# Delta inputs on 8 cores: rows normed one step sooner, the decays' series on GpSimd, the last group's key and query norm in the scan

## Chip, cores and metric

One Trainium2 chip, 8 cores (NeuronCore v2 class), one launch. The time is device microseconds of the slowest core, and the figure that is compared is the median over several executions. The engines are named as in the profile: PE (TensorE), DVE (VectorE), ACT (ScalarE), POOL (GpSimd), SP (the queue that issues DMAs).

## What is computed

Two batches of 2048 rows of 128 columns go through six layers: a top-1 mixture of experts, attention, the mixture again, a routed top-2 mixture (`_L1_ffn_ref`), a gated delta rule (`_L1_attn_ref`) and the routed mixture once more. The change lies in the delta rule's inputs and in the first part of its scan. Cut to that:

```python
h = _rmsnorm(_layernorm(x, ln1_g, ln1_b), rms_in_w)
q = _causal_conv_silu(h @ Wq, conv_q_w); k = _causal_conv_silu(h @ Wk, conv_k_w)
v = _causal_conv_silu(h @ Wv, conv_v_w)
q = _l2norm(q) * Kd ** (-0.5); k = _l2norm(k)
g = -jnp.exp(A_log) * jax.nn.softplus(h @ Wa + dt_bias)
beta = jax.nn.sigmoid(h @ Wb)
o = _gated_delta_rule(q, k, v, g, beta)      # S = S*exp(g); S += k (v - k S) beta; o = q S
```

There are 4 heads with 32 key and 64 value columns, the convolution has 4 taps, and `_l2norm` divides each head's 32 columns by the root of their sum of squares.

## The kernel before, in words

Each core has one batch's 2048 rows, turned so that its own 512 stand last: 16 tiles of 128 rows, 4 groups of 4 tiles. Only the last group needs queries and gates. The program is a sequence of stages, each a block in which every engine has its own written-out order of instructions, with semaphores between them and a barrier at the end. Nothing is scheduled by a planner.

`delta_inputs` (L1853) is the stage in question. The routed mixture ahead of it leaves the second half's rows (tiles 8 to 15, groups 2 and 3) unfinished: each tile still gets two expert outputs, which POOL gathers from DRAM (`Back.gpsimd`, L1184, two indirect DMAs a tile) and DVE adds with two SCALAR_TENSOR_TENSOR instructions (`Back.vector`, L1192 and L1194, a "combine"). The gathered rows lie in the buffer of M.k, into which the normed keys of the groups come later.

For a group of rows, in order of data:
- DVE takes statistics (`row_stats`, L1762, L1765), POOL makes the first root r12 of 4 columns (`first_norm`, L2073 and L2074, a power of -0.5), DVE norms the rows into y (`rows_of`, L2011, L2015, L2016).
- ACT squares y with a sum (L2211), POOL makes the second root r3 (`second_norm`, L2080, L2081), ACT scales y into h (L2119).
- PE turns h (L2235), ACT copies it into hT (L2125), PE projects it on keys, values and, for the last two groups, queries (L2247), on the gate (L2253, last group) and on a and b (L2258). ACT copies every projection twice: times the first tap into acc (L2137) and plain into cv (L2139).
- DVE convolves with the other three taps (`convolve`, L1941, three instructions a projection), ACT takes a tanh (L2147), DVE multiplies (`silu`, L1951).
- PE turns the results back (`naturals`, L2272 to L2275), ACT squares the keys and queries (L2169, L2170), DVE sums each head's 32 columns (`sums`, L1967), POOL makes roots of 16 or, with queries, 32 columns (`deviations`, L1771, L1773, L2061), and DVE multiplies keys and queries by them (`norm`, L1976). ACT copies the values (L2175). `naturals(g)` waits until `norm(g - 1)` has read its bank.

DVE goes through steps 0 to 3, one a group. A step copies the group's a and b (L1985), prepares the convolution's edge for the next group (`halo`), convolves, does `sums` of the group before, silu and gates, and `norm` of the group before. Ahead of steps 1 and 2 stands `finish`: the four combines of a group, its statistics, a wait for r12 and `rows_of`. So group 2's rows are made between steps 0 and 1, group 3's between steps 1 and 2.

After step 3 come the decays g (`Decays`). DVE computes z = a + dt_bias and s = u / (u + 2) of u = exp(-|z|), then a series of seven terms for the softplus: `vector_second`, L1809 to L1817, 19 dependent instructions on 64 columns, and beta. PE sums g over the rows in three products (L1849), ACT takes their exponentials (L1843), DVE finishes with `vector_last` (L1824 to L1829). The last group's roots and norm stand between.

`delta_scan` (L2306) follows. For each of 16 chunks (tiles) POOL makes kb = k times beta (L2546) and gL (L2551), for the last four also qg (L2549); PE turns k and kb (L2871), sums gL (L2877) and forms products (L2889); ACT copies and takes exponentials (L2618, L2629); DVE writes Lt (`lower`, L2731), which needs POOL's chunk one later, since PE takes that first. Between `lower(3)` and `lower(7)` DVE clears buffers (L2821). SP sends Lt's blocks out and loads them as sc_L_blocks, the first half after chunk 7, and DVE begins to invert them (L2467, L2477).

## Time and profile before

| | |
|---|---|
| median of 3 executions (lowest, highest) | 824.2 us (816.72, 831.52) |
| profiled execution | 824.25 us |
| its span on the slowest core, core 1 | 822.5 us |
| spans of the other cores | 807.9 to 812.8 us |
| busy on that core: PE, DVE, ACT, POOL | 580.1, 494.8, 376.4, 302.0 us |
| inputs stage on core 1, POOL's first memset to DVE's last instruction | 465.44 to 575.64 us |

The profile is of one execution on core 1, and all its times are microseconds from that span's start. A timeline gives one row per run of equal instructions; in brackets stand the idle time of the engine ahead of it and what ended it. The groups count all instructions of a line. "PEclk" is the granted clock of PE as a share of 2.4 GHz. An instruction with two waits names the last.

### The profile page before, as it was taken

Reading aid. Unit: us, or ns where it says so; the run is one execution under the profiler, and the core shown is the slowest. Engines: PE = TensorE matmul, PEld = TensorE weight load, DVE = VectorE, ACT = ScalarE, POOL = GpSimd, SP = SyncE. Lnnn points to the kernel's source line nnn. Section 1 sums busy time; section 2 is a strip of 40 time slices with the busy share of each in tenths; the row PEclk is TensorE's granted clock in tenths of the full one; section 3 lists DMA queues with packets and bytes.
Section 4 is the critical chain, followed back from the end, with each engine's and each line's share of the span. In section 5 each row is a group of like instructions: output and inputs, shape, how many; then the busy total and the mean of one; then the engine's idle time right before and its main releaser. Section 6 shows DMA issues by size and latency. Waiting matters only on the chain. (4 is left out here: it accounts for less than half of the span.)

```text
span 822.5 us, 12489 instructions; the slowest of 8 cores (807.9 to 822.5 us)
## 1 busy us (share of the span) xinstructions
PE 580.1 (71%) x3974; PEld 454.9 (55%) x3974; DVE 494.8 (60%) x1294; ACT 376.4 (46%) x941; POOL 302.0 (37%) x400
## 2 busy tenths in 40 slices
PE   0795789999779452979999363352872499954797
PEld 0674578888666431668888322232330177843575
DVE  3699666777568862334545737667559333454586
ACT  1274567667337200334555253462338343414874
POOL 1375211100068653230032372234643883033530
PEclk9997999999959655789999755575777699985898
DMA  3380010100000002111221010000021412024121
GB/s 91 82 234 15 2 27 27 39 2 0 2 4 3 0 34 65 38 61 49 69 75 46 27 42 4 0 1 0 14 49 41 94 57 47 3 76 129 27 49 41
DMA packets 63826, 34.27 MB, mean 42 GB/s; under 512 B 29450, under 2 KB 59538, under 8 KB 63506
## 3 DMA queue, kind: packets, MB, share of 16 engines
q1 hardware_dynamic: 59172, 28.46, 13.3%
q0 software_dynamic: 2048, 4.20, 1.8%
q10 hardware_dynamic: 2544, 0.83, 0.4%
q8 instruction: 34, 0.56, 0.3%
q14 instruction: 28, 0.23, 0.1%
HBM read 21.88 MB, written 11.58 MB: 41 GB/s over the span
## 5 line engine op out<-in xcount | busy, mean ns | idle before, releaser
L621 DVE TENSOR_TENSOR attn_pTl<-psum,expert_parts 128x512 fp32r<-128x512 f32 x64 | 42.3, 683 | 29.4 <-ACT expert_parts L724 29.4
L1184 POOL DMA_INDIRECT gd_k<-slot_out,kept_slot x32 | 31.8, 995 | 70.6 <-DMA slot_out<-moe_y 44.4
L724 ACT ACTIVATE expert_parts<-psum 128x512 fp32r<-128x512 f32 x64 | 37.2, 601 | 27.7 <-PE psum L793 26.8
L714 ACT ACTIVATE gd_k<-psum,attn_neg_bias 128x512 f32<-128x512 f32 x64 | 43.2, 687 | 14.0 <-DVE attn_neg_bias L615 14.0
L1407 DVE TENSOR_TENSOR moe_hl<-psum,moe_hh 128x512 fp32r<-128x512 f32 x46 | 31.7, 689 | 26.8 <-ACT moe_hh L1590 20.3
L1503 POOL DMA_INDIRECT slot_rows<-gd_k,kept_slot x32 | 31.0, 968 | 44.7 <-DVE moe_y L1416 29.6
L1701 PE MATMUL psum<-expert_parts,moe_hh 128*128 x184 | 45.8, 326 | 0.6 <-DVE moe_hl L1407 0.6
L1590 ACT ACTIVATE moe_hh<-psum 128x512 fp32r<-128x512 f32 x46 | 27.5, 597 | 37.3 <-PE psum L1689 34.8
L611 DVE TENSOR_REDUCE attn_chunk_max<-psum 128x1 f32<-128x512 f32 x64 | 41.1, 679 | 1.1 <-PE psum L76 1.1
L481 ACT ACTIVATE mix_side<-psum,mix_coef 128x128 f32<-128x128 f32 x128 | 36.4, 372 | 11.6 <-PE psum L76 11.6
L1703 PE MATMUL psum<-expert_parts,moe_hl 128*128 x184 | 41.3, 225 | 0.0
L1689 PE MATMUL psum<-ident,moe_hf 128*128 128x128 f32 x184 | 31.0, 294 | 12.6 <-ACT moe_hf L1582 10.9
L793 PE MATMUL psum<-ident,gd_k 128*128 128x128 f32 x256 | 37.6, 277 | 3.1 <-DVE attn_pTl L621 2.7
L3031 PE MATMUL psum<-sc_gL,gd_masks 128*128 128x512 f32 (+1 forms) x52 | 22.8, 571 | 22.2 <-DMA T_blocks<-sc_L_blocks 22.2
L793 PEld LDWEIGHTS psum<-ident,gd_k 128*128 128x128 f32 x256 | 31.0, 142 | 11.2 <-issue 5.3
L1701 PEld LDWEIGHTS psum<-expert_parts,moe_hh 128*128 128x128 f32 x184 | 35.5, 193 | 2.8 <-issue 0.8
L1703 PEld LDWEIGHTS psum<-expert_parts,moe_hl 128*128 128x128 f32 x184 | 35.9, 195 | 2.0
L76 PE MATMUL psum<-expert_parts,attn_vh 128*128 128x256 f32 x128 | 36.8, 287 | 0.0
L1113 POOL TENSOR_TENSOR expert_parts<-attn_staged,expert_parts 128x512 fp32r<-128x512 f32 x8 | 10.3, 1291 | 68.9 <-ACT expert_parts L1107 68.9
L76 PE MATMUL psum<-attn_pTl,attn_vh 128*128 128x256 f32 x128 | 35.5, 277 | 0.0
L1582 ACT ACTIVATE moe_hf<-psum 128x512 f32<-128x512 f32 x46 | 27.5, 599 | 17.2 <-PE psum L1673 13.7
L397 DVE SCALAR_TENSOR_TENSOR X<-psum,mix_coef,X 128x128 f32<-128x128 f32 x128 | 34.8, 340 | 1.1 <-PE psum L76 0.9
(462 smaller groups left out, 1926.5 us busy)
## 6 DMA issues: line engine op xcount, KB each, us to landing
slot_rows<-mix_nothing SPq DMA_DIRECT2D x2, 1472.0 KB, 11.0
slot_out<-moe_y SPq DMA_DIRECT2D x46, 64.0 KB
moe_xs<-slot_rows SPq DMA_DIRECT2D x10, 256.0 KB
attn_staged<-in_L_ffn_w_dram SPq DMA_DIRECT2D x8, 256.0 KB, 3.0
gd_expert_w<-in_L_ffn_w_dram SPq DMA_DIRECT2D x2, 1024.0 KB, 7.1
gd_expert_w<-in_L_ffn_w_dram SPq DMA_DIRECT2D x8, 256.0 KB, 6.9
ffn_coef_rows<-coef_scratch SPq DMA_DIRECT2D x8, 256.0 KB, 5.0
X<-in_x_dram SPq DMA_DIRECT2D x4, 256.0 KB, 7.2
```

The lines of the kernel that those rows point to most:

```text
L76: ins = pe_nc.tensor.matmul(out, a, b, start=(start and n == 0), stop=(stop and n == 2), skip_group_check=skip)
L397: ins = nc.vector.scalar_tensor_tensor(x, out(k, e), weight(g * GT + k, e), x, ALU.mult, ALU.add)
L481: nc.scalar.activation(side[:, k, e - E // 2, :], out(k, e), ACT.Copy, scale=weight(t, e))\
L611: ins = nc.vector.tensor_reduce(cmax[:, c:c + 1], psum[:, c, :], AX.X, ALU.max)
L621: nc.vector.tensor_tensor(turned(pTl, i, c), four(TB[c % 2]), turned(pTh, i, c).bitcast(F32), ALU.subtract)\
L714: nc.scalar.activation(prob[:, c * 512:(c + 1) * 512], psum[:, c, :], ACT.Exp, bias=nbias[:, i % 2:i % 2 + 1], scale=SCALE, accum_out=rsum ...
L724: nc.scalar.activation(turned(pTh, i, c), four(TB[c % 2]), ACT.Copy).then_inc(ph_ready, 1)
L793: ins = nc.tensor.transpose(psum[:, TB[c % 2], k * P:(k + 1) * P], prob[:, cols], ident[:])
L1184: self.nc.gpsimd.indirect_dma_start(self.gathered[:, t, k, :], None, self.A["slot_out"][h], bass.IndirectOffsetOnAxis(ap=self.kept.slot[:, ...
L1407: v.tensor_tensor(hl[:, n % 2, :], psum[:, TURN[n % 2], :], hh[:, n % 2, :].bitcast(F32), ALU.subtract)\
L1701: mm(psum[:, Y[n % 2], 0:2 * D], hh[:, n % 2, rows], parts.all[:, bass.ds(cols, 2 * D)], start=(c == 0), stop=(c == FC - 1), skip_group_ch ...
L1703: ins = mm(psum[:, Y[n % 2], 0:D], hl[:, n % 2, rows], parts.all[:, bass.ds(cols, D)], start=False, stop=(c == FC - 1), skip_group_check=True)
```

## The change

It has three parts.

**Rows one step sooner.** `finish` is split. Three combines of group 2 stand ahead of step 0, the fourth and the statistics inside step 0 after the convolution of the first two projections, and `rows_of(2)` behind the first two silus. For group 3 the same is done in step 1, with `rows_of(3)` behind the third projection's convolution and ahead of all silus. `rows_of` waits for r12 itself. On POOL the first norm of group 2 stands after six pairs of gathers, and the last two pairs behind it. `deviations(0)` stays ahead of `first_norm(3)`.

**The decays.** `vector_first` with beta moves to the start of DVE's step 3, ACT's three functions to the start of its step 3. The series leaves DVE: `Decays.gpsimd` has 21 linked POOL instructions on 64 columns, ahead of `deviations(2)`. PE's sums stand ahead of `naturals(3)` and go to one bank with one signal; ACT's exponentials follow its step 3.

**The last group's norm.** In the stage, DVE copies the last group's keys and queries unnormed (L2056, L2058) and sums their squares into M.last_sums (L2060). In the scan POOL takes the roots in four instructions of 8 columns, one ahead of each of chunks 3 to 6 (`last_lengths`, L2617 to L2622), and DVE multiplies keys and queries (two instructions on 512 columns) after `lower(7)`. POOL waits for these ahead of chunk 12. Three memsets on DVE at the scan's start set constants.

```diff
+        v.tensor_tensor(s2[:], s_[:], s_[:], ALU.mult).then_inc(self.series_ready, 1)
+        dve.wait_ge(self.act_ready, 3)
+        ch.link(v.tensor_scalar(M.beta[:], self.tmp[:], 0.5, 0.5, ALU.mult, ALU.add))
+    def gpsimd(self, pool, link):
+        pool.wait_ge(self.series_ready, 1)
+        link(g_.tensor_scalar(po[:], s2[:], 1.0 / 17, 1.0 / 15, ALU.mult, ALU.add))
...
+            link(g_.tensor_tensor(po[:], po[:], s2[:], ALU.mult))
+            link(g_.tensor_scalar(po[:], po[:], 1.0 / k, None, ALU.add))
...
+                    if g == LAST:
+                        dve.wait_ge(ab_done, GROUPS)
+                        decays.vector_first(dve, chain)
                     if ahead:
                         halo(g + 1, 1 - par)
                     convolve(g, par, (0, 1))
+                    if g + 2 <= LAST:
+                        combine(g + 2, 3, GT)
+                        new_stats(g + 2)
                     if prev:
                         sums(g - 1)
                     convolve(g, par, range(2, CONVOLVED[g]))
+                    if g >= 1 and g + 2 <= LAST:
+                        rows_of(g + 2)
                     silu(g, par, 0)
                     silu(g, par, 1)
                     if own(g):
                         gates(g)
+                    if g == 0:
+                        rows_of(2)
...
-                decays.vector_first(dve, chain)
-                sums(GROUPS - 1)
-                decays.vector_second(dve, chain)
-                norm(GROUPS - 1)
                 decays.vector_last(dve, chain)
+                dve.wait_ge(nat_ready, GROUPS)
+                v.tensor_copy(M.k[:, LAST * GT:, :].rearrange("p t k -> p (t k)"), psum[:, NAT + 1, :]).then_inc(k_copied, 1)
...
-                for g in range(GROUPS):
+                for g in range(GROUPS - 1):
+                    if g == LAST - 1:
+                        decays.gpsimd(pool, link)
                     deviations(g, first=(g == 0))
...
+                    g_.tensor_tensor(factors[:, part], lengths[:, part], powers[:, part], ALU.pow).then_inc(length_steps, 1)
...
+                dve.wait_ge(factors_ready, 1)
+                for n, t in enumerate((M.q[:], M.k[:, TILES - GT:, :])):
```

The order on three places, as built. DVE from the first convolution of step 0 to the start of step 1, before (the L1192 and L1194 rows come four times; in_acc is the convolution, in_th the silu, X the rows, in_y the normed rows; names without the buffer's number):

```order
L1941 SCALAR_TENSOR_TENSOR in_acc<-in_cv,gd_convw,in_acc 128x512 x9
L1951 SCALAR_TENSOR_TENSOR in_th<-in_th,in_acc 128x512 x3
L1192 SCALAR_TENSOR_TENSOR X<-gd_k,kept_weights,X 128x128
L1194 SCALAR_TENSOR_TENSOR X<-gd_k,kept_weights,X 128x128
...
L1762 BN_STATS in_stats<-X 128x6 x4
L1765 BN_AGGR mean_var<-in_stats 128x2 x4
L2011 TENSOR_SCALAR in_y<-X,mean_var,in_r 128x128 x4
L2015 TENSOR_TENSOR in_y<-in_y,gd_ln1g 128x512
L2016 TENSOR_TENSOR in_y<-in_y,gd_ln1b 128x512
L1985 COPY gd_ab<-psum 128x32
```

and in the changed kernel, over step 0 alone:

```order
L1948 SCALAR_TENSOR_TENSOR in_acc<-in_cv,gd_convw,in_acc 128x512 x6
L1192 SCALAR_TENSOR_TENSOR X<-gd_k,kept_weights,X 128x128
L1194 SCALAR_TENSOR_TENSOR X<-gd_k,kept_weights,X 128x128
L1762 BN_STATS in_stats<-X 128x6 x4
L1765 BN_AGGR mean_var<-in_stats 128x2 x4
L1948 SCALAR_TENSOR_TENSOR in_acc<-in_cv,gd_convw,in_acc 128x512 x3
L1958 SCALAR_TENSOR_TENSOR in_th<-in_th,in_acc 128x512 x2
L2029 TENSOR_SCALAR in_y<-X,mean_var,in_r 128x128 x4
L2033 TENSOR_TENSOR in_y<-in_y,gd_ln1g 128x512
L2034 TENSOR_TENSOR in_y<-in_y,gd_ln1b 128x512
L1958 SCALAR_TENSOR_TENSOR in_th<-in_th,in_acc 128x512
```

The rows of group 2 have moved from behind the third silu into the step, and three of four combines ahead of it.

POOL between the roots of group 1 and of group 2, before:

```order
L1771 TENSOR_SCALAR in_rq<-in_ss 128x16
L1773 TENSOR_TENSOR in_rqt<-in_rq,in_nh 128x16
L2061 TENSOR_TENSOR in_rq<-in_rqt,in_fac 128x16
L1771 TENSOR_SCALAR in_rq<-in_ss 128x32
L1773 TENSOR_TENSOR in_rqt<-in_rq,in_nh 128x32
L2061 TENSOR_TENSOR in_rq<-in_rqt,in_fac 128x32
```

and in the changed kernel (in_poly is the series, gd_g the decays; its second and third rows come seven times in all):

```order
L1812 TENSOR_SCALAR in_poly<-in_s 128x64
L1814 TENSOR_TENSOR in_poly<-in_poly,in_s 128x64
L1815 TENSOR_SCALAR in_poly<-in_poly 128x64
...
L1816 TENSOR_TENSOR in_poly<-in_poly,in_s 128x64
L1817 TENSOR_SCALAR in_poly<-in_poly 128x64
L1818 TENSOR_SCALAR in_z<-in_z 128x64
L1819 TENSOR_TENSOR in_poly<-in_poly,in_z 128x64
L1821 TENSOR_TENSOR in_poly<-in_poly,in_expA 128x64
L1822 TENSOR_SCALAR gd_g<-in_poly 128x64
L1771 TENSOR_SCALAR in_rq<-in_ss 128x16
L1773 TENSOR_TENSOR in_rqt<-in_rq,in_nh 128x16
L2082 TENSOR_TENSOR in_rq<-in_rqt,in_fac 128x16
```

The series of 21 instructions, which ends in gd_g, now stands ahead of the last `deviations` of the stage, and the roots of 32 columns are gone.

POOL in the scan, changed kernel, from chunk 2 to chunk 3 and the root ahead of chunk 4:

```order
L2579 TENSOR_TENSOR sc_kb<-gd_k,gd_beta 128x128
L2584 TENSOR_TENSOR sc_gL<-gd_masks,gd_g 128x512
L2617 TENSOR_SCALAR sc_lengths<-gd_last_sums 128x32
L2619 TENSOR_TENSOR sc_factors<-sc_lengths,sc_powers 128x8
L2579 TENSOR_TENSOR sc_kb<-gd_k,gd_beta 128x128
L2584 TENSOR_TENSOR sc_gL<-gd_masks,gd_g 128x512
L2619 TENSOR_TENSOR sc_factors<-sc_lengths,sc_powers 128x8
```

Before, only the sc_kb and sc_gL rows stood here; a root of 8 columns has come ahead of each of four chunks.

## Rows read from the trace of the kernel before

**Rows 1.** DVE's timeline, inputs stage: start, us, engine, line, operation [idle <-releaser].
```profile
484.79 0.19 DVE L1985 COPY gd_ab<-psum 128x32 f32<-128x32 f32 x1 [12.28 <-PE psum L2258]
...
496.80 0.69 DVE L1951 SCALAR_TENSOR_TENSOR in_th<-in_th,in_acc 128x512 f32<-128x512 f32 x1 [1.63 <-ACT in_th L2147]
...
502.86 1.11 DVE L2011 TENSOR_SCALAR in_y<-X,mean_var,in_r 128x128 f32<-128x128 f32 x4 [1.44 <-POOL in_r L2074]
...
505.81 4.06 DVE L1941 SCALAR_TENSOR_TENSOR in_acc<-in_cv,gd_convw,in_acc 128x512 f32<-128x512 f32 x6
...
517.74 1.29 DVE L1951 SCALAR_TENSOR_TENSOR in_th<-in_th,in_acc 128x512 f32<-128x512 f32 x2 [4.18 <-ACT in_th L2147]
...
548.13 0.18 DVE L1985 COPY gd_ab<-psum 128x32 f32<-128x32 f32 x1
...
559.16 1.29 DVE L1951 SCALAR_TENSOR_TENSOR in_th<-in_th,in_acc 128x512 f32<-128x512 f32 x2
```

**Rows 2.** ACT's timeline, same stage.
```profile
505.46 0.31 ACT L2211 ACTIVATE in_sg<-in_y 128x128 f32<-128x128 f32 x1 [8.69 <-DVE in_y L2016]
...
508.84 1.28 ACT L2119 ACTIVATE in_h<-in_y,in_r 128x128 f32<-128x128 f32 x4 [2.11 <-POOL in_r L2081]
...
511.39 0.69 ACT L2125 ACTIVATE in_hT<-psum,gd_rmsw 128x512 f32<-128x512 f32 x1 [0.79 <-PE psum L2235]
...
536.44 0.69 ACT L2125 ACTIVATE in_hT<-psum,gd_rmsw 128x512 f32<-128x512 f32 x1 [0.79 <-PE psum L2235]
```

**Rows 3.** POOL's timeline, same stage.
```profile
501.79 1.03 POOL L2074 TENSOR_TENSOR in_r<-in_ve,in_power 128x4 f32<-128x4 f32 x1
...
511.41 0.64 POOL L1771 TENSOR_SCALAR in_rq<-in_ss 128x16 f32<-128x16 f32 x1 [2.66 <-DVE in_ss L1967]
...
512.13 3.39 POOL L1773 TENSOR_TENSOR in_rqt<-in_rq,in_nh 128x16 f32<-128x16 f32 x1
...
557.03 1.10 POOL L2061 TENSOR_TENSOR in_rq<-in_rqt,in_fac 128x16 f32<-128x16 f32 x1
...
567.33 0.22 POOL L1771 TENSOR_SCALAR in_rq<-in_ss 128x32 f32<-128x32 f32 x1 [9.20 <-DVE in_ss L1967]
...
567.63 5.43 POOL L1773 TENSOR_TENSOR in_rqt<-in_rq,in_nh 128x32 f32<-128x32 f32 x1
```

**Rows 4.** DVE's timeline, the stage's tail.
```profile
560.97 0.21 DVE L1797 TENSOR_TENSOR in_z<-gd_ab,gd_dtb 128x64 f32<-128x64 f32 x1
...
563.07 0.23 DVE L1804 TENSOR_TENSOR in_s<-in_s 128x64 f32<-128x64 f32 x1
...
566.02 1.22 DVE L1967 TENSOR_REDUCE in_ss<-in_sq 128x32 f32<-128x1024 f32 x1 [2.73 <-ACT in_sq L2170]
...
575.34 0.30 DVE L1829 TENSOR_TENSOR gd_dec<-gd_dec,gd_keep 128x1 f32<-128x1 f32 x3
```

**Rows 5.** ACT's timeline, the stage's tail.
```profile
564.84 0.60 ACT L2169 ACTIVATE in_sq<-psum 128x512 f32<-128x512 f32 x1 [2.63 <-PE psum L2275]
```

**Rows 6.** POOL's groups by form: line, operation, shapes, count | busy us, mean ns | idle before.
```profile
L2477 POOL TENSOR_TENSOR sc_T_blocks<-sc_T_blocks,sc_outer 128x60 f32<-128x60 f32 x2 | 0.7, 326 | 0.2
...
L1184 POOL DMA_INDIRECT gd_k<-slot_out,kept_slot x32 | 31.8, 995 | 70.6 <-DMA slot_out<-moe_y 44.4 <-DVE moe_y L1416 19.9 <-issue 6.2
```

**Rows 7.** Timelines of POOL, DVE and PE in the scan's first chunks.
```profile
588.85 0.40 POOL L2546 TENSOR_TENSOR sc_kb<-gd_k,gd_beta 128x128 f32<-128x128 f32 x1 [0.27 <-PE psum L2877]
...
599.79 0.69 DVE L2731 TENSOR_TENSOR sc_Lt<-psum,sc_decays 128x512 f32<-128x512 f32 x1 [1.84 <-PE psum L2889]
...
607.04 0.19 DVE L2467 TENSOR_TENSOR sc_outer<-sc_L_blocks,sc_T_blocks 128x31 f32<-128x31 f32 x1 [6.56 <-DMA sc_L_blocks<-L_blocks]
...
594.47 1.91 PE L2877 MATMUL psum<-sc_gL,gd_masks 128*128 128x512 f32 x2
...
597.53 1.76 PE L2877 MATMUL psum<-sc_gL,gd_masks 128*128 128x512 f32 x2
```

**Rows 8.** Window 593 to 598: length, busy us, granted clock (PEclk), DMA share, GB/s.
```profile
593.00:598.00 5.00, 4.75 (x23) 2.70 (x24) 4.24 (x6) 1.80 (x4) 2.66 (x4) 0.50 0.20 31
```

More of the change, by code:

```diff
@@ L1841, in scalar_last @@
         for n, dst in enumerate((self.M.gam, self.M.kap, self.tot)):
-            act.wait_ge(self.pe_ready, n + 1)
-            self.nc.scalar.activation(self.flat(dst), self.psum[:, n, 0:NQ], ACT.Exp).then_inc(self.tot_ready, 1)
+            if n == 0:
+                act.wait_ge(self.pe_ready, 1)
+            self.nc.scalar.activation(self.flat(dst), self.psum[:, 0, n * NQ:(n + 1) * NQ], ACT.Exp).then_inc(self.tot_ready, 1)
     def tensor_sums(self, pe):
@@ L2016, in rows_of, with combine, new_stats @@
                     v.tensor_tensor(rows, rows, tiles4(M.ln1b[:]), ALU.add).then_inc(y_ready, 1)
-                def finish(g):
-                    for t in range((g - 2) * GT, (g - 1) * GT):
+                def combine(g, first, last):
+                    for t in range((g - 2) * GT + first, (g - 2) * GT + last):
                         back.vector(dve, chain, 1, t)
+                def new_stats(g):
                     dve.wait_ge(back.kept.combined, (g + 1) * GT)
@@ L2180, in step @@
                 def step(g, par, prev=True, ahead=2, older=True):
+                    if g == LAST:
+                        decays.scalar_first(act)
                     if prev:
@@ L2223, in _ @@
                     step(g, g % 2, prev=(g >= 1), ahead=min(2, GROUPS - 1 - g), older=(g >= 2))
-                decays.scalar_first(act)
-                squares(GROUPS - 1)
+                decays.scalar_last(act)
+                act.wait_ge(nat_ready, GROUPS)
+                act.wait_ge(ss2_ready, GROUPS - 1)
+                a_.activation(sq2[:, 0, :], psum[:, NAT, :], ACT.Square).then_inc(q_squared, 1)
+                act.wait_ge(k_copied, 1)
+                a_.activation(sq2[:, 1, :], psum[:, NAT + 1, :], ACT.Square).then_inc(sq2_ready, 1)
                 values(GROUPS - 1)
-                decays.scalar_last(act)
             @block.tensor
@@ L2334, in delta_scan @@
         ss, rt, r = (sb(n, [P, OWN_TILES, H]) for n in ("square_sums", "square_means", "roots"))
+        lengths, powers, factors, scales = (sb(n, [P, 2 * GT * H]) for n in ("lengths", "powers", "factors", "scales"))
+        factors_set, length_steps, factors_ready, last_normed = (
+            sem(n) for n in ("factors_set", "length_steps", "factors_ready", "last_normed"))
         Dl = sb("delta", [P, 2, VAL])
@@ L2575, in causal, with last_lengths @@
                                      base=0, channel_multiplier=-1).then_inc(caus_ready, 1)
+                def last_lengths(n):
+                    pool.wait_ge(factors_set, 3)
+                    part = slice(8 * n, 8 * n + 8)
+                    if n == 0:
+                        g_.tensor_scalar(lengths[:], M.last_sums[:], 0.25, RMS_EPS, ALU.mult, ALU.add).then_inc(length_steps, 1)
+                        pool.wait_ge(length_steps, 1)
+                    g_.tensor_tensor(factors[:, part], lengths[:, part], powers[:, part], ALU.pow).then_inc(length_steps, 1)
+                    if n == 3:
+                        pool.wait_ge(length_steps, 5)
+                        g_.tensor_tensor(factors[:], factors[:], scales[:], ALU.mult).then_inc(factors_ready, 1)
                 decay_sums(0)
@@ L2579, in _ @@
                 for c in range(2, TILES + 1):
+                    if 3 <= c < 7:
+                        last_lengths(c - 3)
+                    if c == TILES - GT:
+                        pool.wait_ge(last_normed, 2)
                     if c < TILES:
@@ L2810, in norm @@
                     v.tensor_tensor(o, o, r[:, n].unsqueeze(2).to_broadcast([P, H, VD]), ALU.mult).then_inc(o2_ready, 1)
+                for t, value in ((powers[:], -0.5), (scales[:, 0:GT * H], 0.5 * float(KD) ** -0.5), (scales[:, GT * H:], 0.5)):
+                    v.memset(t, value).then_inc(factors_set, 1)
                 v.memset(TB[:], 0.0).then_inc(eye_zero, 1)
@@ L2822, in _ @@
                     lower(RING - 5 + n)
+                dve.wait_ge(factors_ready, 1)
+                for n, t in enumerate((M.q[:], M.k[:, TILES - GT:, :])):
+                    t = t.rearrange("p t (h k) -> p (t h) k", k=KD)
+                    v.tensor_tensor(t, t, factors[:, n * 16:(n + 1) * 16].unsqueeze(2).to_broadcast([P, GT * H, KD]), ALU.mult)\
+                        .then_inc(last_normed, 1)
                 dve.wait_ge(L_loaded, 16)
```

54 lines of the change are left out of this document (29 added, 25 removed).

## The prediction

> **What bounds the kernel now.** I read the table of cores first: the slowest core's span is 822.5 us in an execution of 824.25 us, so 1.75 us lie around the span; the median of the three runs is 824.2 us, the same time. I then followed the timelines of DVE, ACT and POOL through the inputs stage (465.4 to 576.5 us), because the change lies there and in the first chunks of the scan that follows.
>
> The reader should see a chain that goes round several engines and hardly overlaps. At 502.86 us DVE begins to norm the third group's rows [rows 1]. ACT, idle for 8.69 us, starts on them at 505.46, waits 2.11 us for POOL's second root, scales at 508.84, and turns the group at 511.39; the fourth group is turned at 536.44, 25.05 us later [rows 2]. In each such step DVE waits 4.18 us for ACT's tanh [rows 1]. The last step, from 548.13 to 560.45, has no gap on DVE: six convolution instructions take 4.06 us, and so on [rows 1]. Then comes a tail: the transposes are seen by ACT at 564.84, DVE's reduction starts at 566.02, POOL takes 5.43 us for 32 columns of roots, and DVE ends at 575.64 [rows 3, 4, 5].
>
> **Rows sooner, first step.** Four combines and the statistics took 3.93 us between 497.49 and 502.86, less the wait of 1.44 [rows 1]; I count a combine as 0.65, the statistics as 1.3. Three combines now stand ahead of step 0, where DVE is idle for 12.28 us [rows 1]: free. They need POOL's first three pairs of gathers. The fourth combine and the statistics lie inside step 0, which had a wait of 1.63 us ahead of its last silu [rows 1]. I let rows_of(2) start when both silus are done, at 495.2; it takes 2.6 us (502.86 to ACT's 505.46), so y is there at 497.75 in place of 505.46. ACT squares (1.27 us, 505.46 to 508.84 less 2.11), to 499.0. POOL has the statistics at 491.4 and its root by 493.4, then issues the last four gathers at 1.0 us [rows 6] and 0.27 between: 498.4, in time for the second root. Done 501.0, scaled from 501.1. That is 7.75 us before 508.84, and the third group is turned at 503.65.
>
> **Second step.** DVE leaves step 0 at 498.4 (before 497.49), does three combines, copy and halo to 500.85, six convolutions to 504.9, combine and statistics to 506.9, sums(0) to 507.6. Now comes the new wait. rows_of(3) needs POOL's first_norm(3), which stands behind deviations(0): 0.64 + 3.39 + 0.22 and gaps is 4.4 us [rows 3], to 512.1, and two instructions of 0.2 and 1.03 us [rows 3] bring 513.45. DVE finishes its third convolution (2.3 us: it was done at 517.74 - 4.18, and the sums at 511.3, rows 1 and 3) at 509.9 and then waits 3.5 us; behind the waiting instruction stand silu(1, 0..2), norm(0) and so PE's naturals(1). rows_of(3) ends at 516.05, the silus at 518.0, norm(0) at 518.6. ACT and POOL need 4.6 us from y to the scaled rows (505.46 to 508.84 plus 1.28, rows 2): 520.65. PE has naturals(1) first, 518.7 to 521.5, then turns the fourth group; ACT's row that was at 536.44 comes at 522.7: 13.7 us sooner. Of the 7.9 us that combine, statistics and rows took in each step, nearly twice 7 are won. The third step then runs as before (ACT is what DVE waits for, 4.18 us), so step 3 starts at 548.13 - 13.65 = 534.5.
>
> **Last step and series.** In step 3 DVE first does vector_first and beta: 560.97 to 563.30 [rows 4] is 2.3 us, with beta 2.6. It had no gap, so all of it is on DVE's path: the silus end at 534.5 + 12.3 + 2.6 + 0.2 = 549.6. The series itself leaves DVE and becomes 21 linked POOL instructions on 64 columns, from 537.0. Alone each takes about 0.3 us (0.326 us for 60 columns, rows 6) and 0.08 between them: 8.0 us. But POOL is not alone. The same kind of instruction takes 0.64 us for 16 columns while DVE convolves and 0.22 us for 32 columns while DVE idles, and once 1.10 [rows 3]; the times fit a POOL instruction that gets in only where one of DVE's ends, each 4.06 / 6 = 0.68 us. So I count one per DVE instruction: six, then two beside the reduction, six, two with the first silus, three beside the gates (0.3 us each), two with the last silus: 21 at 549.6, which is 12.6 us in place of 8.0. The Trainium skill's page "SBUF — State Buffer", section "Who interferes with whom", says that a DVE instruction with two SBUF inputs contends with a GpSimd instruction that reads SBUF, and whoever comes second is blocked; convolution and silu have two such inputs, the gates one. By that rule the stretch is as I count it, and the trace agrees (0.64 against 0.22 us).
>
> The ends: 545 (nothing is held up) and, if each instruction misses every second opening, 12 are done at 549.6 and nine more cost 3.4 us, 553.0. Then POOL does deviations(2), 16 columns, 3.7 us with DVE idle: 553.3. DVE waits 3.7 us for it with norm(2) behind; PE's naturals(3) wait for norm(2): 554.0. From there ACT sees them 3.87 us later (560.97 to 564.84, rows 4 and 5): 557.8. PE's sums and ACT's exponentials start at 549.6 and lie under it. Left at the end are a copy of k, a copy of q and a reduction on DVE, 0.6 + 0.6 + 1.22 [rows 4], with ACT's two squares (0.60) between: 560.3. The stage ended at 575.64. **Gain 15.3 us**, of which 13.65 come from the rows; the tail gives only 1.7, since the series on POOL and deviations(2) behind it take what the move of the last norm sets free.
>
> **The scan's part.** POOL gets four root instructions of 8 columns, one on 32 columns ahead and one behind. The price of 8 columns is not in the trace: 4 cost 1.03 and 32 cost 5.43, so 1.65 on the line between them; 16 at 3.39 is the upper bound [rows 3]. So 7.6 us (up to 14.5) go between chunks 3 and 6, where POOL's rhythm is 1.66 us a chunk with 0.27 idle [rows 7]. What covers it: DVE's memsets held up chunks 3 to 8 until 599.79. Chunk 3 came at 588.85 - 4 x 1.66 = 582.2. With the roots POOL has chunk 8 ready at 597.8, on the old clock, and DVE's lower(7) comes at 599.3 if PE is quick. PE was granted 0.50 of its clock (1.2 GHz) in 593 to 598, where one chunk's sums started 3.06 us after the other's [rows 7, 8]. If the gaps that the roots open let PE sink to that level from the start, it needs 3.06 us a chunk throughout and lower(7) comes at 604: +4.3. I take +1.8. The two late multiplications on DVE, 1.3 us, lie in its idle 6.56 us ahead of 607.04 [rows 7]; if the factors came after 605 they would show.
>
> All later work moves with it: 824.25 - 15.3 + 1.8 = 810.75; PE sits idle 6 to 8 us less ahead of each projection, for which I take off another 0.7: **810.0 us**, a ratio of 0.983.
>
> **Rivals.** *The series runs undisturbed.* For it: the 1.10 us row is one of few, and no DVE row gets longer. Then POOL is done with the series at 545 and with the roots by 549.8, DVE no longer waits, the stage ends 3.8 us sooner: 806.2. The Trainium skill's "GPSIMD Engine Reference", section "Engine selection", advises VectorE for elementwise work and calls GpSimd about twice as slow on two inputs; by it, from DVE's 0.23 [rows 4], an instruction would be some 0.45, an estimate, and the series 3 us longer than undisturbed: between this rival and my forecast.
> *POOL and PE both late.* Series until 553.0 (+3.4) and PE at its lower level through chunks 3 to 8 (+2.5 over my value): 815.9. For it: the granted clock of 0.50 already seen; against: POOL's tensor_tensor rows mostly got in at the first opening.
> *Slower than before: a small POOL instruction has a price of its own, whatever its columns.* Place: series and last_lengths. If 1.10 us [rows 3] is what each of the 21 costs even with DVE idle, they take 21 x 1.18 = 24.8 us, +12.2; if 8 columns cost what 16 did, 3.39, the scan loses 7 more: 829.2. It decides from 0.92 us an instruction (with the roots at 3.39). Against it: 60 columns took 0.326 us.
>
> **How the numbers follow.** Forecast 0.50, undisturbed series 0.22, both late 0.24, slower 0.04. The range 802 to 819 takes in the first three with some 3 us for the spread of runs (816.7 to 831.5 before). 2% is about what a measurement of this kernel can tell from no change; it lies at 807.7 below. The undisturbed series is under it three times in four, my forecast three times in ten, the others hardly: faster 0.34, same 0.64, slower 0.02 (840.7 is beyond even the last rival).
>
> **What would show it.** Right: ACT's hT rows about 25 us apart become 19; DVE's third rows_of waits some 3.5 us for POOL's L2095; the ab copies of steps 0 and 3 some 50 us apart where they are 63.3; the series 12 to 13 us on POOL with durations of 0.5 to 0.7; DVE waiting about 4 us for in_rq ahead of norm(2); the stage (POOL's first memset to DVE's last instruction) 95 us long where it was 110; POOL's 8-column roots near 1.65. Wrong: series instructions of 0.3 us throughout, or of 1.1; a wait of DVE for factors_ready; chunk 8 of the scan over 3 us later from the scan's start; combines waiting for gathers.

## The result

The changed kernel takes 806.4 us, the median of six runs (805.0 to 808.2); the kernel before had 822.3 beside it. The ratio is 0.983, with a 95% interval of 0.980 to 0.986: 16 us less. Timed again later, on another chip, the ratio was 0.979 (0.973 to 0.984).

The profiled executions are 824.25 and 806.63 us, 17.6 apart, and for the slowest core (core 1 in both) nearly all of it lies between four marks: DVE's copy of `ab` in step 0, the same copy in step 3, DVE's last instruction of the stage, and DVE's first outer product in the scan.

| core 1, us | before | after | saved |
|---|---|---|---|
| start to copy of ab, step 0 | 484.79 | 483.46 | 1.33 |
| from there to the copy of ab, step 3 | 63.34 | 48.31 | 15.03 |
| from there to DVE's last instruction | 27.51 | 26.90 | 0.61 |
| POOL's first kb to the first outer product | 30.55 | 30.09 | 0.46 |
| all the rest | | | 0.2 |

The first row is no gain of the change: POOL's first memset of the stage came 1.33 us sooner too (464.11 against 465.44), and from there to the copy it is 19.35 us in both.

DVE's timeline of the changed kernel in the inputs stage, core 1, at the places of [rows 1] and [rows 4]:

```profile
483.46 0.19 DVE L1992 COPY gd_ab<-psum 128x32 f32<-128x32 f32 x1 [2.75 <-PE psum L2287]
...
493.32 1.11 DVE L2029 TENSOR_SCALAR in_y<-X,mean_var,in_r 128x128 f32<-128x128 f32 x4
...
511.32 1.12 DVE L2029 TENSOR_SCALAR in_y<-X,mean_var,in_r 128x128 f32<-128x128 f32 x4 [3.67 <-POOL in_r L2095]
...
526.42 1.29 DVE L1958 SCALAR_TENSOR_TENSOR in_th<-in_th,in_acc 128x512 f32<-128x512 f32 x2 [2.84 <-ACT in_th L2171]
...
531.77 0.18 DVE L1992 COPY gd_ab<-psum 128x32 f32<-128x32 f32 x1
...
534.47 4.25 DVE L1948 SCALAR_TENSOR_TENSOR in_acc<-in_cv,gd_convw,in_acc 128x512 f32<-128x512 f32 x6
...
543.34 1.45 DVE L1958 SCALAR_TENSOR_TENSOR in_th<-in_th,in_acc 128x512 f32<-128x512 f32 x2
...
551.62 0.69 DVE L1983 TENSOR_TENSOR gd_k<-psum,in_rq 128x512 f32<-128x512 f32 x1 [4.31 <-POOL in_rq L2082]
...
557.45 1.22 DVE L2060 TENSOR_REDUCE gd_last_sums<-in_sq 128x32 f32<-128x1024 f32 x1
```

The copies of ab are 48.3 us apart. The third group's rows start at 493.32, inside step 0 and without a wait; the fourth's stand in step 1 behind a wait of 3.67 us for POOL. The convolution of six instructions takes 4.25 us where it took 4.06, two silus 1.45 where they took 1.29. The new wait of the last step is 4.31 us, for in_rq. ACT's timeline, at the places of [rows 2] and [rows 5]:

```profile
501.99 0.69 ACT L2149 ACTIVATE in_hT<-psum,gd_rmsw 128x512 f32<-128x512 f32 x1 [0.79 <-PE psum L2264]
...
520.08 0.69 ACT L2149 ACTIVATE in_hT<-psum,gd_rmsw 128x512 f32<-128x512 f32 x1 [0.26 <-PE psum L2264]
...
556.09 0.60 ACT L2253 ACTIVATE in_sq<-psum 128x512 f32<-128x512 f32 x1 [6.01 <-PE psum L2304]
```

The third and the fourth group are turned 18.1 us apart in place of 25.05. POOL's timeline, as in [rows 3]:

```profile
510.28 1.01 POOL L2095 TENSOR_TENSOR in_r<-in_ve,in_power 128x4 f32<-128x4 f32 x1
...
534.41 0.25 POOL L1812 TENSOR_SCALAR in_poly<-in_s 128x64 f32<-128x64 f32 x1 [8.55 <-DVE in_s L1804]
534.75 0.65 POOL L1814 TENSOR_TENSOR in_poly<-in_poly,in_s 128x64 f32<-128x64 f32 x1
535.48 0.71 POOL L1815 TENSOR_SCALAR in_poly<-in_poly 128x64 f32<-128x64 f32 x1
536.27 0.51 POOL L1814 TENSOR_TENSOR in_poly<-in_poly,in_s 128x64 f32<-128x64 f32 x1
536.87 0.70 POOL L1815 TENSOR_SCALAR in_poly<-in_poly 128x64 f32<-128x64 f32 x1
...
547.55 0.44 POOL L1822 TENSOR_SCALAR gd_g<-in_poly 128x64 f32<-128x64 f32 x1
...
548.35 2.93 POOL L1773 TENSOR_TENSOR in_rqt<-in_rq,in_nh 128x16 f32<-128x16 f32 x1
...
564.92 1.65 POOL L2619 TENSOR_TENSOR sc_factors<-sc_lengths,sc_powers 128x8 f32<-128x8 f32 x1
```

The series runs from 534.41 to 547.99: 21 instructions in 13.6 us. The middle rows show its rhythm: a pair starts every 1.4 us, or one instruction for each of DVE's of 0.7 us. `deviations(2)` stands behind it and ends at 551.58, which is what DVE waits for. The scan, as in [rows 7] and [rows 8], POOL and DVE, then windows of 5 us (length, busy us of PE, PEld, DVE, ACT and POOL, granted clock):

```profile
578.43 0.40 POOL L2579 TENSOR_TENSOR sc_kb<-gd_k,gd_beta 128x128 f32<-128x128 f32 x1
...
580.04 0.40 POOL L2579 TENSOR_TENSOR sc_kb<-gd_k,gd_beta 128x128 f32<-128x128 f32 x1 [0.21 <-PE psum L2935]
...
582.34 0.69 DVE L2782 TENSOR_TENSOR sc_Lt<-psum,sc_decays 128x512 f32<-128x512 f32 x1 [0.63 <-PE psum L2947]
...
583.57 0.68 DVE L2879 TENSOR_TENSOR gd_k<-gd_k,sc_factors 128x512 f32<-128x512 f32 x1
589.62 0.19 DVE L2500 TENSOR_TENSOR sc_outer<-sc_L_blocks,sc_T_blocks 128x31 f32<-128x31 f32 x1 [5.37 <-DMA sc_L_blocks<-L_blocks]
```

```profile
565.00:570.00 5.00, 3.51 (x25) 1.37 (x24) 1.62 (x3) 1.96 (x4) 5.00 (x6) 1.00 0.17 26
570.00:575.00 5.00, 3.48 (x20) 1.30 (x20) 3.90 (x4) 1.37 (x3) 5.00 (x5) 1.00 0.00 0
575.00:580.00 5.00, 3.72 (x29) 1.65 (x29) 4.03 (x5) 1.97 (x5) 4.75 (x8) 1.00 0.18 30
580.00:585.00 5.00, 4.85 (x36) 2.27 (x36) 3.62 (x6) 2.94 (x6) 4.20 (x6) 1.00 0.26 41
```

DVE's last `lower` of the first eight chunks comes at 582.34, 22.8 us after POOL's first kb (559.53); before it was 23.3. PE's granted clock is 1.00 (2.4 GHz) throughout, where [rows 8] had 0.50.

Of the experiments below, e4, e6, e7 and e8 were first timed on a chip on which several cores showed a mean clock of 0.82 or less in most executions, where others have 0.84 to 0.85, so of these four only the stage lengths are used and not the times (813.2, 823.4, 820.2 and 827.3 us), and e4 and e8 were timed again.

### The profile page after: what moved, and what is told of

Its sections match the earlier page's. It is cut to its first block and busy times, and to the rows that moved or that the text cites. A ratio compares the mean times of both kernels' runs of the same rounds, so it can differ in the third digit from the quotient of the medians.

```text
span 804.5 us, 12498 instructions; the slowest of 8 cores (790.6 to 804.5 us)
## 1 busy us (share of the span) xinstructions
PE 579.1 (72%) x3974; PEld 453.7 (56%) x3974; DVE 490.5 (61%) x1280; ACT 376.3 (47%) x941; POOL 313.9 (39%) x424
## 5 line engine op out<-in xcount | busy, mean ns | idle before, releaser
L1590 ACT ACTIVATE moe_hh<-psum 128x512 fp32r<-128x512 f32 x46 | 27.5, 598 | 35.8 <-PE psum L1689 32.7
L481 ACT ACTIVATE mix_side<-psum,mix_coef 128x128 f32<-128x128 f32 x128 | 36.3, 372 | 13.4 <-PE psum L76 13.4
L1689 PE MATMUL psum<-ident,moe_hf 128*128 128x128 f32 x184 | 31.0, 294 | 12.6 <-ACT moe_hf L1582 11.8
L1582 ACT ACTIVATE moe_hf<-psum 128x512 f32<-128x512 f32 x46 | 27.6, 600 | 18.9 <-PE psum L1673 14.0
```

What stands on the lines that cost most here:

```text
L481: nc.scalar.activation(side[:, k, e - E // 2, :], out(k, e), ACT.Copy, scale=weight(t, e))\
```

## Experiments

The stage lengths below are taken from DVE's and POOL's timelines by the marks of the table, as the median of the eight cores. Where nothing was changed the second and third columns agree within 0.3 us. The first, among kernels with the same order up to step 3, lies between 46.8 and 48.4, because one of its steps has two lengths (see the last section): in e8b five of the eight cores had the short one, in e1, e6 and e7 four, in the changed kernel two. A time of the whole program is known to 4 or 5 us, so the experiments are read by stages and only checked by times.

```
kernel                  ab 0 to 3  ab 3 to end  kb to outer   us      ratio (95%)
before                    60.7       27.5         30.1       822.3
changed                   48.3       26.8         30.1       806.4   0.983 (0.980-0.986)
changed, second timing    48.3       26.7         30.0       807.5   0.979 (0.973-0.984)
e1 rows only              47.7       27.5         30.1       808.1   0.986 (0.980-0.992)
e2 root first             44.9       26.8         29.9       803.1   0.977 (0.973-0.981)
e3 deviations between     48.4       23.0         29.9       804.4   0.980 (0.976-0.983)
e5 series on DVE          48.3       26.5         30.0       805.5   0.979 (0.975-0.982)
e6 DVE idle               47.6       30.8         29.8       -
e7 no roots               47.7       26.8         29.3       -
e8b last norm in stage    46.8       34.1         29.3       813.7   0.991 (0.987-0.994)
e4b both orders           44.9       23.0         30.0       802.5   0.973 (0.969-0.978)
e9 tail more              45.2       21.4         30.1       798.0   0.968 (0.964-0.973)
```

**e1, the rows alone.** The kernel before with `finish` split, `rows_of` moved and POOL's gathers reordered, exactly as in the diff; the rest untouched.

> The kernel before with the first edit alone: the second half's rows normed one step sooner; series, last norm and scan as before. My theory from the two traces: the rows give nearly all. From the copy of ab in step 0 to that in step 3 it is 63.34 us before and 48.31 us after, 15.0 us less, while from step 3's copy to the end of DVE's stage it is 27.51 and 26.90 us, and the scan gained 0.5. So rows only: 48.3 us between the copies, a time of 807 to 808 us, 14 to 15.5 us under before. Rival (the terms of my prediction): rows 13.65, and the rest of the change worth what is missing to the 16 us measured, so 808.6 or more, with 49.7 us between the copies. Second rival: the three edits work only together (the series on DVE and the 5.43 us root hold the tail, which then shows): gain under 11 us.

Measured: 47.7 us between the copies (48.55 on core 1), 27.5 from there to the end, as before, 808.1 us and a ratio of 0.986. The rows alone give 13.4 us (821.5 in that call); the other two edits together give 0.7 us in the stage, and in the time an amount that these runs can't tell from zero. By the marks (48.55 on core 1 against 48.3 and 49.7) the first theory holds, though its time came out at the rival's edge; that the three edits need each other is ruled out. The median of 47.7 is no gain over the changed kernel's 48.3: it is four cores with the short step 2, and the other four have 48.4 to 48.6.

**e8 and e8b, the third edit taken back.**

```diff
-                for g in range(GROUPS - 1):
+                for g in range(GROUPS):
                     if g == LAST - 1:
                         decays.gpsimd(pool, link)
...
+                sums(LAST)
+                norm(LAST)
```

> The changed kernel with the third edit taken back: the last group's sums, its 32-column root on POOL and its norm are in the inputs stage again, the scan has no roots; the series stays on POOL. My theory: behind the reduction stand 6.1 us of POOL and two multiplications of 1.3 us, less the copies of 1.3: from step 3's copy to the end 33.2 us in place of 26.9; the scan stays at 30.0; time 812.5, 6.3 us over the changed kernel, and slower than rows alone (808), since before the series lay under that root and cost nothing. Rival: the scan gives back 1.8 us, so 810.8. Second rival (the tail gives only 1.7 in all, so its parts are worth little each): under 3 us over the changed kernel.

> The third edit taken back, timed again on another chip, as the first timing was disturbed while its stage was clear: 34.0 us from step 3's copy of ab to the end of the stage (26.8 in the changed kernel), 29.3 us in the scan's first part (30.1). Theory: what these two say in sum, 6.4 us over the changed kernel, ratio to the kernel before 0.989 to 0.992 and so no better than rows alone (0.986). Rival: the first timing's ratio of 1.003 is the truth, the time is as before, and the three edits are worth nothing unless the last norm moves.

Measured in both: 34.0 and 34.1 us from the copy to the end, 29.3 in the scan's first part; in the second 813.7 us and 0.991, as the sum of the two says. The rival of e8b is out. That e8b is slower than the rows alone is shown by the stage; the intervals of the two ratios overlap. POOL's timeline of e8b's stage, core 1, shows why the parts look so unlike their sum:

```profile
549.34 0.44 POOL L1822 TENSOR_SCALAR gd_g<-in_poly 128x64 f32<-128x64 f32 x1
549.86 0.20 POOL L1771 TENSOR_SCALAR in_rq<-in_ss 128x16 f32<-128x16 f32 x1
550.15 2.93 POOL L1773 TENSOR_TENSOR in_rqt<-in_rq,in_nh 128x16 f32<-128x16 f32 x1
560.14 0.22 POOL L1771 TENSOR_SCALAR in_rq<-in_ss 128x32 f32<-128x32 f32 x1 [6.76 <-DVE in_ss L1974]
560.44 5.43 POOL L1773 TENSOR_TENSOR in_rqt<-in_rq,in_nh 128x32 f32<-128x32 f32 x1
```

Before, the series stood on DVE (567.16 to 571.88) under that 5.43 us root [rows 3] and cost nothing, and `vector_first` under PE's transposes. The second edit alone brings `vector_first` and the wait for `deviations(2)` onto the path: 34.1 against 27.5 with rows only, 6.6 us *slower*. The third takes out 7.3 in the stage and pays 0.7 in the scan (30.0 against 29.3, see e7). Each of the two is large; together they are 0.7 us in the stage. The scan's 29.3 us without roots is less than the 30.1 of the kernel before and of e1, which have none either; the section on the scan comes back to that.

**e5, the second edit taken back.** The 19 instructions of the series on DVE behind `vector_first`, in step 3.

```diff
+        for k in (13, 11, 9, 7, 5, 3, 1):
+            ch.link(v.tensor_tensor(po[:], po[:], s2[:], ALU.mult))
+            ch.link(v.tensor_scalar(po[:], po[:], 1.0 / k, None, ALU.add))
...
-                    if g == LAST - 1:
-                        decays.gpsimd(pool, link)
```

> The changed kernel with the second edit taken back: the series of 19 instructions on DVE, right behind the seven of vector_first at the head of step 3, none on POOL. My theory: 4.7 us (567.16 to 571.88 before, alone on DVE) come on DVE's path, but the wait for in_rq (4.31 us) goes, since deviations(2) is not held up by the series, and DVE's convolution and silus lose what POOL's instructions made them longer (4.25 to 4.06, 1.45 to 1.29, about 0.7 in all): time as the changed kernel within 0.7 us. Rival (the series' move pays, as it takes 4.7 us off DVE): 3 to 5 us slower than the changed kernel. Second rival: faster by over 1 us, as POOL free of the series lets something else start sooner.

Measured: 26.5 us, 0.3 under the changed kernel; 805.5 us. 4.7 us more on DVE's path and nothing lost. POOL's `deviations(2)` (here 539.32 to 544.49, the copy at 527.23) is done long before DVE comes for it. So once the last norm is in the scan, it makes no difference where the series runs, as long as `deviations(2)` stands behind it: what POOL takes off DVE comes back as DVE's wait. The rival, 3 to 5 us slower, is out.

**e6, the series with DVE idle.** DVE waits for g_ready behind `vector_first`.

> The changed kernel, with DVE held in step 3 behind vector_first until the series on POOL has written g. This measures the disputed cost by itself. My theory (the series instructions wait for the ends of DVE's two-input instructions): with DVE idle no series instruction is longer than 0.45 us, with gaps 0.43 us each, 21 take 9.0 us where 13.6 were; the six convolution instructions go back from 4.25 to 4.06 us; DVE no longer waits for in_rq; from step 3's copy to the end 26.9 + 8.7 - 4.3 - 0.7 = 30.6 us. Rival (a small GpSimd instruction has a price of its own of 0.6 to 0.7 us): 21 take 13.6 us as before, 36 us from the copy to the end.

POOL's and DVE's timelines, core 1:

```profile
532.60 0.25 POOL L1812 TENSOR_SCALAR in_poly<-in_s 128x64 f32<-128x64 f32 x1 [8.56 <-DVE in_s L1804]
532.93 0.32 POOL L1814 TENSOR_TENSOR in_poly<-in_poly,in_s 128x64 f32<-128x64 f32 x1
533.33 0.39 POOL L1815 TENSOR_SCALAR in_poly<-in_poly 128x64 f32<-128x64 f32 x1
...
541.06 0.44 POOL L1822 TENSOR_SCALAR gd_g<-in_poly 128x64 f32<-128x64 f32 x1
...
541.60 4.06 DVE L1948 SCALAR_TENSOR_TENSOR in_acc<-in_cv,gd_convw,in_acc 128x512 f32<-128x512 f32 x6 [8.99 <-issue]
```

Alone, a product takes 0.32 us and a sum 0.37 to 0.39, the whole series 8.9 us (532.60 to 541.50). Beside DVE's convolution the same two took 0.51 to 0.65 and 0.70, and the series 13.6. The six convolution instructions went back from 4.25 to 4.06. From the copy to the end it is 30.8 us, 30.6 expected. That a small POOL instruction has a high price of its own is refuted; both engines pay when they meet, POOL 4.7 us and DVE under 1.

**e7, no roots in the scan.** `last_lengths` left out; the last group's keys and queries are multiplied by the constant 0.5 instead of their roots' factors.

> The changed kernel without last_lengths: POOL's four 8-column roots and its two multiplications in the scan are left out, the last group's keys and queries are scaled by a constant in their place. My theory now: DVE's memsets and lower() set the pace there, the roots lie under them: from POOL's first kb to DVE's first outer product, 30.04 us in the mean over the cores, stays within 0.3 us, and the time within 1 us of the changed kernel. Rival (the term of my prediction): the roots cost 1.8 us, so 28.2 us and a time of 804.5; three cores of the kernel before, the ones with 28.2 to 29.4 us, speak for it.

Measured: 29.3 us in the median (29.24 to 29.54 over the cores), 0.7 under the 30.0 to 30.1 with the roots. Cores 4 and 5, the only two with a mean clock above 0.82, have 29.46 and 29.54, so 0.5 to 0.7. Neither theory has it: the roots are not free and do not cost 1.8. e8b, which has no roots either, shows the same 29.3. Of some 7.1 us put on POOL (four of 1.65, and 0.22 and 0.25), 0.7 is seen.

**e2, the root ahead of deviations(0).**

```diff
+                    if g == 0:
+                        first_norm(3)
                     deviations(g, first=(g == 0))
                     if g == 0:
-                        first_norm(3)
                         second_norm(3)
```

> The changed kernel with one POOL order turned: first_norm(3) ahead of deviations(0). DVE's wait of 3.67 us for the fourth group's root, ahead of rows_of(3) in step 1, should be gone. My theory: behind it stand silu(1, 0..2), norm(0), PE's naturals(1) and with them the fourth group's turn, so the time falls by the wait: between the copies of ab of steps 0 and 3 44.8 us in place of 48.3, 803 us, 3.3 us under the changed kernel. Rival: the wait only moves, to norm(0) on in_rq (deviations(0) now ends 1.2 us later) or to ACT's tanh in step 2 (2.84 us twice there, longer then): a gain under 1 us.

Measured: 44.9 us between the copies (45.27 on core 1) and 803.1 us. DVE's timeline of step 1, core 1:

```profile
507.01 1.11 DVE L2029 TENSOR_SCALAR in_y<-X,mean_var,in_r 128x128 f32<-128x128 f32 x4
...
511.32 0.69 DVE L1958 SCALAR_TENSOR_TENSOR in_th<-in_th,in_acc 128x512 f32<-128x512 f32 x1 [0.52 <-ACT in_th L2172]
```

The wait of 3.67 us is gone. In its place stands one of 0.52 for ACT's tanh, so step 1 is 3.1 us shorter (14.74 against 17.87), and the rival, a gain under 1 us, is out.

**e3, deviations(2) within the series.** Behind k = 9 of the series `deviations(2)` is issued; in the tail `tensor_sums` stands behind PE's transposes, ACT's squares ahead of `scalar_last`, and DVE's copies ahead of `vector_last`.

> The changed kernel with deviations(2) put between the seventh and the eighth of the 21 series instructions, and behind norm(2) the order turned: PE's naturals(3) ahead of the decays' sums, ACT's squares ahead of the exponentials, DVE's copies ahead of vector_last. My theory: DVE's wait of 4.31 us for in_rq ahead of norm(2) is what the series costs; without it naturals(3) start at 548.0 in place of 552.4, the reduction ends near 554.3, and vector_last, 1.2 us, follows: stage 3.0 us shorter, 803.4 us. The series ends at 551.0 in place of 548.0. Rival: 16 columns of root beside DVE's convolution and silus take longer than 3.39 us and put the series' end behind 553, PE's sums and ACT's exponentials then end the stage: gain under 1 us, or none.

Measured: 23.0 us from the copy to the end, 3.8 less, more than the 3.0 expected; 804.4 us. POOL and DVE, core 1:

```profile
537.82 0.58 POOL L1771 TENSOR_SCALAR in_rq<-in_ss 128x16 f32<-128x16 f32 x1 [0.51 <-POOL in_poly L1815]
538.49 3.30 POOL L1773 TENSOR_TENSOR in_rqt<-in_rq,in_nh 128x16 f32<-128x16 f32 x1
541.87 1.07 POOL L2084 TENSOR_TENSOR in_rq<-in_rqt,in_fac 128x16 f32<-128x16 f32 x1
...
546.42 0.37 POOL L1815 TENSOR_SCALAR in_poly<-in_poly 128x64 f32<-128x64 f32 x1
...
548.98 0.44 POOL L1824 TENSOR_SCALAR gd_g<-in_poly 128x64 f32<-128x64 f32 x1
...
545.22 0.68 DVE L1985 TENSOR_TENSOR gd_k<-psum,in_rq 128x512 f32<-128x512 f32 x1
549.68 0.69 DVE L2057 COPY gd_k<-psum 128x512 f32<-128x512 f32 x1 [3.78 <-PE psum L2307]
```

`norm(2)` at 545.22 starts with no wait, and the series ends at 549.42 under PE's transposes. The run changes the place of `deviations(2)` and the order of the tail together; what each is worth was not run apart. It is 3.5 us shorter than e5, which has the series on DVE and the tail as in the changed kernel; the series on DVE with the tail turned was not run.

**e4 and e4b, both orders,** and **e9, more in the tail** (below: PE's part; the last five POOL instructions of the series, not six as the expectation has it, become four on DVE in `vector_series_end`, ahead of the copies).

> Both turned orders in one kernel: first_norm(3) ahead of deviations(0), and deviations(2) within the series with the tail's order turned. My theory: the two waits are apart on one path, so their gains add: 45.3 us between the copies of ab of steps 0 and 3 (48.3 in the changed kernel), 23.0 us from there to DVE's last instruction of the stage (26.9), 6.9 us under the changed kernel, 799.5 us. Rival: all cores share memory in the last part of the program, so what a core wins ahead is partly lost there (contention, all arrive together): under 4 us, 802.5 or more.

> The changed kernel once more, on the same chip and among the same runs as the next two, as the base to compare them with: 806.4 us, ratio to the kernel before 0.981 to 0.983; 48.3 us between the copies of ab of steps 0 and 3, 26.9 from there to the end of the stage, 30.0 from POOL's first kb to DVE's first outer product.

> Both turned orders, timed again beside the changed kernel, since its stage was as expected (45.2 and 23.0 us) but the cores of the first timing were disturbed. Theory as before: 6.9 us under the changed kernel, 799.5 us. Rival: under 4 us, because the last part of the program takes part of it back.

```diff
+                    pe.wait_ge(s2_ready, convolutions(g) + Q + 1)
+                    for t in range(GT):
+                        turn_back(0, t * P, Q, t)
+                    pe.wait_ge(nat_used, g)
+                    for t in range(GT):
+                        ins = turn_back(1, t * P, K, t)
+                    ins.then_inc(nat_ready, 1)
```

> Both turned orders, and in the tail of step 3 two more: PE turns the values and queries of the last group as soon as their silus are done, and only the keys behind norm(2) (before, all 16 transposes stood behind norm(2)); and the last instructions of the series, behind the product with s, are four on DVE in its idle time behind norm(2) in place of six on POOL. My theory: naturals(3) end near 547.3 in place of 549.5 and g is ready near 547.8 in place of 549.4 (clock of the kernel with deviations(2) between), so the stage's tail is 21.3 us in place of 23.0; 1.7 us under both orders. Rival: DVE waits for POOL's polynomial, since more of its instructions now meet DVE's silus, and starts its copies late: under 0.5 us.

Measured beside the changed kernel on one chip: 807.5, 802.5 and 798.0 us. Both orders add in the stage (45.2 and 23.0 in the first profile, 44.9 and 23.0 in the second, as each alone) and give 7.1 us there; the time shows 5.0, which lies between theory and rival and is no finer than the interval allows. e9's tail is 21.4 us where 21.3 was expected; it is 9.5 us under the changed kernel, where the stage says 8.3, and its ratio of 0.968 (0.964 to 0.973) to the kernel before is the best here. Its time beats both given kernels.

## Why the prediction was right, and where it was not

**The time** was forecast at 810.0 us and came at 806.4: inside the range, in the right direction and with rows sooner as nearly the whole gain. Several terms under it were off, and they partly cancelled.

**Rows, first step.** The combines ahead of step 0 did wait for gathers (3.75 us at most), which the prediction had named as a sign against it; but they wait inside DVE's idle stretch, which still has 2.75 us left ahead of the copy of ab, so they were free, as the 19.35 us to the copy in both traces say. rows_of(2) came 9.86 us after the copy of ab, where 10.4 was reckoned, and the turned group at 18.5 where 18.9 was.

**Rows, second step.** The wait of 3.5 us for POOL's L2095 came as 3.67 us, at the place named, and e2 shows that what stands behind it hung on it: without it step 1 is 3.1 us shorter. hT's rows are 18.1 us apart, 19.05 forecast. That the third step would keep its wait of 4.18 us did not hold word for word: DVE waits 2.84 us there, because there is less of the group's turn left when its convolution is done; the distance from hT to the copy of step 3 is 11.69 us in both traces, which is what the sum used. Of the 1.4 us by which the rows gave more than the 13.65 forecast, 0.3 is there at the third group's hT and 1.3 at the fourth's.

**The base of that term** was the weak point. The forecast compared with core 1, whose step 0 took 20.55 us before. On the other seven it took 17.3 to 18.1 us, as the copies of ab in steps 0 and 1 on core 3 of the kernel before show:

```profile
482.37 0.19 DVE L1985 COPY gd_ab<-psum 128x32 f32<-128x32 f32 x1 [11.75 <-PE psum L2258]
...
499.84 0.18 DVE L1985 COPY gd_ab<-psum 128x32 f32<-128x32 f32 x1
```

That is 17.5 us. Core 1 lost its 3.1 us in PE's part: it turned the next group 1.0 us later behind the copy, and ACT took that group's three projections at 489.24, 492.16 and 495.08, on core 3 at 485.83, 487.48 and 489.58, though PE's granted clock was 0.50 (1.2 GHz) on both while it projected. What held PE there is open. The median core had 60.7 us between the copies of steps 0 and 3, so the rows are worth 12.4 us on it and 15.0 on core 1. The median core's 13 us in the stage are nearly all of what its span lost from one profile to the other (810.1 to 796.4, 13.7 us). The time is that of the slowest core and fell by 16; the 2 to 3 us between them are within what e1's interval leaves open.

**Last step and series.** Rightly forecast: one series instruction for each DVE instruction (0.51 to 0.70 us each), and a wait of DVE for in_rq ahead of `norm(2)`, 4.31 us where about 4 was said. The Trainium skill's page "SBUF — State Buffer", section "Who interferes with whom", has the second comer of such a pair blocked; e6 agrees for POOL (0.32 against 0.51 to 0.65 us), and DVE was held up a little too (4.06 to 4.25). Mis-sized: the series took 13.6 us, not 12.6, and DVE's own instructions from the first convolution of the step to the last silu took 12.84 us where they took 12.22, 0.6 us longer, for which the sum had at most 0.2. So the end came 26.9 us after the copy in place of 25.8, and the tail gave 0.6 us in place of 1.7. The undisturbed series (8.0 us, rival one) measures 8.9 by e6, and only with DVE idle. The price of 1.10 us an instruction of the rival on the slower side is refuted. The estimate of 0.45 us for an instruction, twice DVE's 0.23 by the Trainium skill's "GPSIMD Engine Reference", section "Engine selection", is too high here: e6 has 0.32 for two inputs, 1.4 times DVE's, and the undisturbed series is 0.9 us over rival one's 8.0 and not 3. An instruction with one input is the dearer on POOL (0.37 to 0.39, on DVE 0.20).

**Two side figures** do not come out of the prediction's own numbers; nothing measured rests on them. Of 21 openings every second is 10 or 11, not the 12 taken for the late series. And the instruction price from which the last rival is slower than before is 0.86 us by its own numbers: 824.2 is 5.0 under its 829.2, over 21 instructions 0.24 under 1.10.

**The scan.** The root of 8 columns took 1.65 us, as interpolated. The term of +1.8 us failed, in size and on core 1 in sign: 0.5 less there, and 0.7 more by e7 and e8b where the clock is the same. What was overlooked is PE's clock. The forecast took the fall to 0.50 that [rows 8] shows as something that the change could only bring forward. Over the cores it looks different. At 15 to 20 us into the scan, the granted clock, a mean over 5 us of its levels 0.50 and 1.00 (1.2 and 2.4 GHz), lies at 0.55 to 0.73 on six of eight cores of the kernel before and on five of e1, and at 1.00 on all cores of the changed kernel and of e2, e3, e5, e7, e8b, e4b and e9. Core 1 of e1 has the fall, core 2 has not:

```profile
575.00:580.00 5.00, 4.52 (x20) 1.83 (x16) 4.31 (x5) 1.47 (x4) 1.40 (x2) 0.59 0.17 26
```

```profile
572.00:577.00 5.00, 3.60 (x26) 1.67 (x25) 4.31 (x5) 2.05 (x5) 2.80 (x4) 1.00 0.19 29
```

All kernels without the fall have `vector_first` in step 3; roots in the scan (not in e7 and e8b) and the engine of the series (DVE in e5) make no difference. In e1 the five cores with the fall took 30.1 to 30.6 us, the three without 29.2 to 29.8. So the changed kernel pays 0.5 to 0.7 us for the roots and seems to get about as much back where the clock used to fall. The kernel before is less clean, since two of its cores at 0.72 and 0.73 took 28.2 and 28.6 us, the least of all. So that the clock gives this back is argued and not shown; why the clock stays up was not tried by itself and remains open. The 0.7 us taken off for a PE less idle can't be found in a row of its own.

**The sum on core 1:** 1.33 us from before the stage, 1.4 more from the rows, 1.1 less from the tail and 2.3 from the scan, less the 0.7 for PE, make 3.2 us of the 3.4 between 810.0 and the profiled 806.63.

## What to carry over

Work moved to an idle engine is won only if nothing stands behind it in that engine's queue: 4.7 us of series taken off DVE came back as a wait of 4.3 us for the root queued behind it, and another order on POOL, with the tail's order turned to suit, gave 3.8 us (e3) without moving any more work. Ask of an edit what it lay under before: two edits here measured 6.6 us slower and 7.3 us faster in the stage, one after the other, and together 0.7 us faster. Take the base of a term from the median core, not the slowest, and read small gains from marks within a stage, which repeat to 0.3 us where no step has two lengths, and the program's time does not.

## What the runs showed of the hardware that was not expected

A step of the stage has two lengths on one and the same code, by PE's granted clock. In the changed kernel, step 2 took 15.55 us on core 1 and 13.76 on core 6. PE's first projections on core 1, and the window over them:

```profile
520.91 2.04 PE L2276 MATMUL psum<-in_hT,gd_wk 128*128 128x512 f32 x2 [0.87 <-ACT in_hT L2149]
```

```profile
521.00:526.00 5.00, 5.00 (x6) 1.66 (x7) 2.52 (x4) 2.47 (x5) 4.20 (x3) 0.52 0.02 5
```

The same on core 6:

```profile
509.64 1.10 PE L2276 MATMUL psum<-in_hT,gd_wk 128*128 128x512 f32 x2 [0.87 <-ACT in_hT L2149]
```

```profile
510.00:515.00 5.00, 4.55 (x13) 1.99 (x12) 3.78 (x6) 4.18 (x8) 4.35 (x3) 1.00 0.02 5
```

and DVE's timeline there:

```profile
513.61 1.29 DVE L1958 SCALAR_TENSOR_TENSOR in_th<-in_th,in_acc 128x512 f32<-128x512 f32 x2 [1.05 <-ACT in_th L2171]
```

Two matmuls of 512 columns take 2.04 us at a clock of 0.52 and 1.10 at 1.00 (1.2 and 2.4 GHz for nearly all of the window), and DVE's first wait of the step for ACT's tanh falls from 2.84 to 1.05 us. In the kernel before, step 2 took 17.7 us on all eight cores. With the rows sooner it takes 15.2 to 15.6 on most, and 13.6 to 14.1 on one to five of the eight in each profiled execution, which moves the median of a kernel's stage by up to 1.6 us (46.8 in e8b, 48.4 in e3). In every step 2 of at most 14.1 us, over all the runs, the granted clock of the 5 us behind the first 4.7 was 1.00, and in the others 0.50 to 0.71. What decides it stayed open.

GpSimd's power is dear by column more than by instruction: 1.01 us for 4 columns, 1.65 for 8, 2.93 for 16 and 5.43 for 32 where DVE did little beside it, and 3.39 for 16 beside DVE's convolution. The first four lie within 0.03 us of 0.38 and 0.158 for each column.
